# Making kv·Wo one head per step, with its raw weights loaded from another queue

### Which function is being tuned?

```python
q, k, v = x @ Wq.T + bq, x @ Wk.T + bk, x @ Wv.T + bv        # x: layernorm of (4, 1024, 512)
sq, sk = elu(q) + 1, elu(k) + 1                              # 16 query heads, 4 key heads, D = 128
kv = einsum('bhsd,bhse->bhde', sk, v)                        # per batch and key head
attn = einsum('bhsd,bhde->bhse', sq, kv) / (sq . sk.sum(s) + 1e-6)
y = x0 + layernorm(attn.reshape(b, s, 2048) @ Wo.T)
# then a mixture of experts: choose 4 of 32 experts per token, experts, shared expert
out = y + layernorm(routed(layernorm(y)) + shared(layernorm(y)))
```

### Which lines change?

Head j of a group is made in another place of the four steps: head 0 behind the output of step 0, head 1 ahead of the output of step 1, head 2 behind it, head 3 at the very start of step 2. Heads 1, 2 and 3 go to `ka_ps`, head 0 to `kb_ps`. The raw piece of Wo is loaded by ScalarE's queue, one per step, three pieces ahead; the high and low parts are made over all four steps. The output waits for each head's block by itself, and ScalarE's copy of head 3 waits for the single buffer alone (`t_ms`). On VectorE, `choose` is moved behind the step's `queries` (the min-add).

```diff
@@ SyncE
             def load_wo(k):
-                if k < 4 * G * NCH // 2:
-                    sp.wait_ge(p_wo, max(k - 1, 0))
-                    sp.dma_start(raw[:, k % 2, :], d["wo"][k % H, :, :]).then_inc(in_wo[k % 2], 16)
+                sp.dma_start(raw[:, k % 2, :], d["wo"][k, :, :]).then_inc(in_wo[k % 2], 16)
...
-                    if makes(n):
-                        load_wo(made(n) * HPG + 2)        # t == 0; + 3 at t == 1
...
-                    if makes(n + 1):
-                        load_wo(made(n + 1) * HPG)        # t == 3
-                        load_wo(made(n + 1) * HPG + 1)
@@ GpSimd
+                if t == 1 and makes(n):
+                    wo_low(made(n) * HPG + 2)
                 if live(s):
                     products(s)
...
-                if t == 0 and makes(n):
-                    wo_low(made(n) * HPG + 2)
-                if t == 1 and makes(n):
-                    wo_low(made(n) * HPG + 3)
+                if t >= 1 and makes(n):
+                    wo_low(made(n) * HPG + t + 2)
...
-                if t == 3 and makes(n + 1):
-                    wo_low(made(n + 1) * HPG)
-                    wo_low(made(n + 1) * HPG + 1)
@@ ScalarE
+            def load_wo(k):
+                if k < HPG * G * NCH // 2:
+                    act.wait_ge(p_wo, k - 1)
+                    act.dma_start(raw[:, k % 2, :], d["wo"][k % H, :, :]).then_inc(in_wo[k % 2], 16)
...
                 if j == 3:
-                    act.wait_ge(t_out, TPC * n)
+                    act.wait_ge(t_ms, n)
...
+                if t == 2 and makes(n):
+                    state_high(n, 3, ka_ps)
                 if live(s):
                     queries(s)
-                if t == 0 and makes(n):
-                    state_high(n, 0, ka_ps)
+                if makes(n):
+                    load_wo(made(n) * HPG + t + 3)
                 if t == 1 and makes(n):
-                    state_high(n, 2, kb_ps)
+                    state_high(n, 1, ka_ps)
+                    wo_high(made(n) * HPG + 3)
...
                 if t == 0 and makes(n):
-                    state_high(n, 1, kb_ps)
+                    state_high(n, 0, kb_ps)
                 if t == 1 and makes(n):
-                    wo_high(made(n) * HPG + 3)
-                    state_high(n, 3, ka_ps)
+                    state_high(n, 2, ka_ps)
...
+                if t != 1 and makes(n):
+                    wo_high(made(n) * HPG + t + 2)
@@ VectorE
+                if t == 2 and makes(n):
+                    state_low(n, 3, ka_ps)
+                if m is not None and t == 2:
                     sum_keys(m)
...
-                    if g == 3 and t >= 1:
-                        choose(e1, t - 1)
...
                 if live(s):
                     queries(s)
...
+                    state_low(n, 1, ka_ps)                # t == 1
+                if e1 is not None and g == 3 and t >= 1:
+                    choose(e1, t - 1)
@@ TensorE
-                if t == 0 and makes(n):
-                    pe.wait_ge(d_ml, made(n) * HPG + HPG)
...
+                    if t == 0 and makes(n):
+                        pe.wait_ge(d_ml, made(n) * HPG + j + 1)      # in output, per head
...
+                if t == 2 and makes(n):
+                    pe.wait_ge(d_ml, made(n) * HPG + 3)
+                    make(n, 3, ka_ps)
                 if live(s):
                     query(s)
...
                 if t == 1 and makes(n):
-                    pe.wait_ge(d_ml, made(n) * HPG + 2)
-                    make(n, 2, kb_ps)
+                    pe.wait_ge(d_vl, tiles)
+                    pe.wait_ge(a_ks, tiles // TPB)
+                    pe.wait_ge(d_xt, keys_before(n + 1))
+                    make(n, 1, ka_ps)
...
-                    make(n, 1, kb_ps)                     # t == 0, behind the output
+                    pe.wait_ge(d_ml, made(n) * HPG)
+                    make(n, 0, kb_ps)
                 if t == 1 and makes(n):
-                    pe.wait_ge(d_xt, keys_before(n + 1))
-                    make(n, 3, ka_ps)
+                    pe.wait_ge(d_ml, made(n) * HPG + 2)
+                    make(n, 2, ka_ps)
```

More of the change, by code:

```diff
@@ L379, in slot @@
                         load_res(e, 1)
-                    if makes(n):
-                        load_wo(made(n) * HPG + 3)
                     if n < NCH * G and not makes(n):
@@ L384, in slot @@
                 if t == 2:
-                    if makes(n):
-                        keep_m(n)
                     if n + 1 < NCH * G and not makes(n + 1):
@@ L392, in slot @@
                         sp.dma_start(rows(x1, e), acc[:, :, :]).then_inc(st_mid, 16)
+                if t == 2 and makes(n):
+                    keep_m(n)
                 if n < G - 1 and t >= 1:
@@ L442, in wo_low @@
             def wo_low(k):
+                if k >= HPG * G * NCH // 2:
+                    return
                 pool.wait_ge(a_wo, k + 1)
@@ L627, in prep @@
                     wo_high(1)
+                    load_wo(2)
                     keep_key_sum(0)
@@ L648, in slot @@
                     keys_high(m)
-                if t == 0 and makes(n):
-                    wo_high(made(n) * HPG + 2)
                 if c < NCH and (g, t) in ((3, 2), (3, 3)):
@@ L670, in slot @@
                         wq_high(i)
-                if t == 3 and makes(n + 1):
-                    wo_high(made(n + 1) * HPG)
-                    wo_high(made(n + 1) * HPG + 1)
+                if t != 1 and makes(n):
+                    wo_high(made(n) * HPG + t + 2)
                 if e1 is not None and (g, t) in ((1, 3), (2, 3)):
@@ L999, in slot @@
                     count_earlier(e2)
-                if t == 0 and makes(n):
-                    state_low(n, 0, ka_ps)
                 if t == 1 and makes(n):
-                    state_low(n, 2, kb_ps)
+                    state_low(n, 1, ka_ps)
+                if e1 is not None and g == 3 and t >= 1:
+                    choose(e1, t - 1)
                 if m is not None and t == 3:
@@ L1008, in slot @@
                 if t == 0 and makes(n):
-                    state_low(n, 1, kb_ps)
+                    state_low(n, 0, kb_ps)
                 if t == 1 and makes(n):
-                    state_low(n, 3, ka_ps)
+                    state_low(n, 2, ka_ps)
                 if live(s - 1):
@@ L1187, in slot @@
                     if makes(n):
-                        pe.wait_ge(d_ml, made(n) * HPG + 3)
+                        pe.wait_ge(d_ml, made(n) * HPG + 1)
                     turn_norm(e1, 2, kb_ps)
@@ L1220, in slot @@
                     pe.wait_ge(a_ks, m // TPB)
-                    if makes(n):
-                        pe.wait_ge(d_ml, made(n) * HPG + 1)
                     turn(m)
```

### What does the profiler show before the change?

One profiled execution on the slowest core, in us unless ns is written; L12 is line 12 of the kernel. 1 busy time (PEld: TensorE's weight loads), 2 busy tenths in 40 slices (PEclk: granted clock), 3 DMA queues, 4 the chain that ended last, 5 costly groups with the idle time before them and its releaser, 6 DMA issues. The chain is left out here.

```text
span 2055.9 us, 26948 instructions
## 1 busy us (share of the span) xinstructions
PE 1787.9 (87%) x8617; PEld 1473.8 (72%) x8617; DVE 1255.2 (61%) x2482; ACT 684.6 (33%) x1192; POOL 811.0 (39%) x649
## 2 busy tenths in 40 slices
PE   5877779997899998899998898942899969999996
PEld 4656668876788786677787676831799958888875
DVE  4444436565567666657657666452678846666666
ACT  2332323332332233333223332210455534333331
POOL 1223322225324325423415426143677743444443
PEclk9999889998999999999999999975899989999998
DMA  5345577435555544445545475310899961232222
GB/s 167 135 149 198 200 275 269 175 140 191 193 197 183 188 159 161 157 168 215 180 167 184 168 260 167 120 48 23 288 326 318 319 231 51 80 95 83 65 67 82
DMA packets 137951, 351.69 MB, mean 171 GB/s; under 512 B 26462, under 2 KB 37614, under 8 KB 126328
## 3 DMA queue, kind: packets, MB, share of 16 engines
q1 hardware_dynamic: 108664, 321.68, 44.6%
q10 hardware_dynamic: 8704, 16.78, 2.1%
q0 software_dynamic: 20480, 11.94, 2.1%
HBM read 254.53 MB, written 151.00 MB: 197 GB/s over the span
## 5 line engine op out<-in xcount | busy, mean ns | idle before, releaser
L452 POOL TENSOR_TENSOR a_q_exp<-a_sq,a_ksum 128x512 f32<-128x512 f32 x128 | 164.6, 1286 | 598.0 <-DVE a_sq L745 598.0
L66 PE MATMUL a_out_ps<-a_mo,a_st 128*128 128x512 f32 x512 | 214.1, 418 | 21.8 <-DVE a_st L763 21.7
L68 PE MATMUL a_out_ps<-a_mo,a_st 128*128 128x512 f32 x512 | 208.7, 408 | 0.0
L67 PE MATMUL a_out_ps<-a_mo,a_st 128*128 128x512 f32 x512 | 208.6, 407 | 0.0
L66 PE MATMUL a_q_ps<-a_wq,a_xq 128*128 128x512 f32 x512 | 203.4, 397 | 3.7 <-POOL a_wq L439 3.7
L67 PE MATMUL a_q_ps<-a_wq,a_xq 128*128 128x512 f32 x512 | 202.5, 395 | 0.0
L68 PE MATMUL a_q_ps<-a_wq,a_xq 128*128 128x512 f32 x512 | 201.8, 394 | 0.0
L1579 POOL DMA_INDIRECT s_got<-expert_rows,s_slot x128 | 148.4, 1159 | 116.1 <-DVE s_slot L1738 59.4
L751 DVE TENSOR_REDUCE a_norm<-a_q_exp 128x4 f32<-128x512 f32 x128 | 87.7, 685 | 151.4 <-POOL a_q_exp L452 151.4
L578 ACT ACTIVATE a_q_exp<-a_q_ps 128x512 f32<-128x512 f32 x128 | 76.5, 597 | 264.9 <-PE a_q_ps L68 253.0
L745 DVE SCALAR_TENSOR_TENSOR a_sq<-a_q_exp,a_sq 128x512 f32<-128x512 f32 x128 | 88.0, 687 | 89.0 <-ACT a_sq L580 88.5
(11 more groups left out here) (236 smaller groups left out, 4609.4 us busy)
## 6 DMA issues: line engine op xcount, KB each, us to landing
a_wq<-wq_split SPq DMA_DIRECT2D x56, 1024.0 KB, 6.9
kv_wo_split<-a_mo SPq DMA_DIRECT2D x16, 1536.0 KB, 5.6
a_mo<-kv_wo_split SPq DMA_DIRECT2D x16, 1536.0 KB, 8.2
x_turned_split<-a_xt SPq DMA_DIRECT2D x32, 512.0 KB, 2.9
a_xq<-x_turned_split SPq DMA_DIRECT2D x32, 512.0 KB, 5.3
a_raw<-in_wo SPq DMA_DIRECT2D x64, 256.0 KB, 5.2
slot_rows<-a_x_res SPq DMA_DIRECT2D x8, 2048.0 KB, 12.6
e_x_in<-slot_rows SPq DMA_DIRECT2D x32, 512.0 KB, 6.1
```

The lines of the kernel that those rows point to most:

```text
L66: pe.matmul(out, lhs[0], rhs[0], start=first, stop=False, skip_group_check=True)
L67: pe.matmul(out, lhs[0], rhs[1], start=False, stop=False, skip_group_check=True)
L68: return pe.matmul(out, lhs[1], rhs[0], start=False, stop=last, skip_group_check=True)
L452: pool.tensor_tensor(tokens(q_exp[:, :]), tokens(sq[:, s % 2, :]), ksum[:, b % 2, g * D:(g + 1) * D].rearrange("p (a d) -> p a d", a=1).to ...
```

### How long did it take before?

| | us |
|---|---|
| median of 3 runs (lowest, highest) | 2052.11 (2049.19, 2053.46) |
| profiled execution, its own time | 2057.65 |
| its span | 2055.9 |
| TensorE busy | 1787.9 (87%) |
| VectorE busy | 1255.2 (61%) |
| GpSimd busy | 811.0 (39%) |
| ScalarE busy | 684.6 (33%) |

### What was predicted before the run?

TensorE was taken as the limit in the attention phase, with waits for Wo's blocks and the slow clock behind them removable. 2052 - 92 of gains + 14 of new waits = 1974 us, between 1945 and 2008.

### What happened to the run time?

Change in run time: -2.6%.

| | before, us | after, us |
|---|---|---|
| median of 4 runs each | 2051.06 | 2000.39 |
| lowest, highest | 2049.19, 2053.46 | 1993.96, 2000.92 |
| span of the profiled execution | 2055.9 | 1999.0 |
| TensorE busy in it | 1787.9 | 1773.2 |
| mean granted clock | 0.938 | 0.948 |

The change makes the kernel faster: 50.7 us, a ratio of 0.9736 with an interval of 0.9705 to 0.9767. The forecast was 1974 us, with a range of 1945 to 2008. So the sign is right and the time is in the range, but 78 us of gain were forecast and 51 came. The profiled execution of the kernel before is some 4 us longer than the slowest of its timed runs, so the two profiles differ by 57 us where the medians differ by 51.

The account below looks back on a forecast made before the run.

Parts of the forecast that it names:

- the squeeze: Attention phase: four blocks in two steps with two raw buffers make TensorE wait for one block's chain; named waits 91 us.
- 28 us from chunk 0: Chunk 0, which took 183 us at granted clock 0.89: expected gain from spreading the blocks and loading earlier, 28 us.
- 26 each from chunks 2 and 4: Chunks 2 and 4, which make blocks: expected gain 26 us each; chunk 2 took 181 us before.
- 12 from chunk 6: Chunk 6, which has no keys' work to fill its steps: expected gain 12 us.
- 14 us of new waits: Taken off the gain: head 3 for head 2's split, head 1 for the turned tile's low part, group 1's queries behind statistics.
- The 155 us that were thought possible: Length a block-making chunk could come down to: chunk 1's 144 us plus 11 us for the blocks' own matmuls.
- the prediction's strongest way to the other side: ScalarE and GpSimd, waiting in order, stall queries behind late raw pieces: 6 us in 16 groups, about 2060 us; slower 0.04.
- The routing choice: Moving it behind the queries' min-add gives a few microseconds at most; not counted in the forecast.

### Why was the prediction right in direction and 27 us too high in gain?

**The waits were forecast rightly, their cause only in part.** The prediction said that TensorE waits for the parts of one block (raw load, high and low part, product, split) because four blocks are squeezed into two steps. The waits were there, but the squeeze isn't what had to go: with the blocks left in their old places and only the loads issued earlier, by ScalarE, the kernel took 1996.1 us, all of the gain. The main cause is that the raw pieces of Wo were asked for too late, above all in chunk 0, where 41.3 of the 57 us between the two profiles were won. The kernel before issued the pieces of heads 0 and 1 at the end of the very step that splits them. In chunk 0 they landed 5.7 us later, and TensorE stood 7.98, 7.76 and 5.56 us for them in three groups; with the loads issued earlier in the same queue, these waits were 0.53 us each.

The queue has a second part. In chunk 0 it also carries stores of 2 MB of zeros, and a piece issued behind two of them landed after 13.3 us, on ScalarE's queue beside them after 5.4. So the ingredients replace each other: a piece that is asked for early needs a queue without the zeros ahead of it (1996.1 us), or new places of the blocks, which leave it the time (1996.4 us with the loads on SyncE's queue). A single ingredient gave 34 of some 57 us: the earlier issue alone on SyncE's queue 2019.0 us, the new places without it 2019.4, against 2053. The other queue without the earlier issue wasn't run; that it wouldn't cure the three largest waits is argued from the 5.7 and 5.4 us, which are nearly the same. The prediction took the change as one and didn't ask which part was needed.

**The terms were mis-sized.** The forecast took 28 us from chunk 0, 26 each from chunks 2 and 4, 12 from chunk 6, and set 14 us of new waits against them. Measured, by the same loads in both traces: 41.3, 12.1, 12.8, and 9.4 us *lost*.

- Chunk 0 was too low. From 104 us on, TensorE's waits in it fell from 50.2 to 16.6 us, and the same 717 recorded matmuls were busy for 160.2 us and not 167.8, at a granted clock of 0.94 and not 0.90. The 155 us that were thought possible came from chunk 1, and chunk 0 has less for TensorE to do: it was busy for 137.6 of chunk 0's 149 us after.
- Chunks 2 and 4 were too high, as they were taken from the difference to a chunk that makes no blocks, and not from their own waits. Chunk 2 had only 20.7 us of waits to lose (sum of those on TensorE's timeline), and with the change it has 11.9; most of the rest of its 12.1 us is clock (the same 905 recorded matmuls 190.2 us and not 194.7, at 0.97 and not 0.94). Two of the new waits, 3.66 us each, lie in group 1: one for the turned tile's low part, which VectorE makes behind the second normalization's statistics, and one because ScalarE stood in order at its own load. That second one is close to the prediction's strongest way to the other side, ScalarE and GpSimd stalling in order behind late pieces; it came once in each of chunks 2, 4 and 6 and not in all 16 groups. With the load moved behind the copy of head 1, it fell from 3.66 to 0.38 us.
- Chunk 6 had the wrong sign. It has no keys' work to fill a step, so a step is shorter, and heads 1, 2 and 3, which now share one bank of PSUM, wait for each other's split: 12.5 of 16.4 us of waits on TensorE, against 12.9 in all before. The other 6 us are clock: the same 683 recorded matmuls were busy for 153.65 us and not 147.76, at a granted clock of 0.93 and not 0.97; some 3 of them need not come from the places (see the last section). That the new places cost here is shown by the runs: 175 to 180 us in all kernels that have them, 168 to 171 in all that don't. That the shared bank does it is read from the names of the waits; no run with two banks was made.
- The new waits were too low at 14 us. From chunk 0 to chunk 6, TensorE's waits for the split of the block made before sum to 21.1 us, and two kinds that were there before grew: those of the output for the turned queries from 7.0 to 17.1 us, those of the queries for Wq's low part from 3.7 to 10.1. Together this is 38 us. Those for Wq all lie in chunk 0, where GpSimd now makes a low part of Wo in step 3 ahead of those of Wq.

That the time came out within the range is in part luck: with 28 us from chunk 0 it would have been some 2014 us, above the range's 2008 (an estimate: the 2000.4 measured and the 13 us that this chunk gave beyond the forecast). One sum of the prediction doesn't come out either: 16 waits of 6 us on top of its 1974 give 2070 us, and not the 2060 of its way to the other side.

Chunk 6 before (first row) and after (second), cut at the same loads, with length, busy time of TensorE, its weight loads, VectorE, ScalarE and GpSimd, granted clock and DMA:

```profile
1068.40:1229.00 160.60, 147.76 (x683) 119.32 (x682) 108.91 (x259) 56.47 (x104) 66.00 (x54) 0.97 0.54 197
```

```profile
1002.00:1172.00 170.00, 153.65 (x683) 123.69 (x682) 104.62 (x264) 55.31 (x102) 66.24 (x52) 0.93 0.50 181
```

**The routing choice** was said to give a few microseconds at most. It gave none: with the choice back in its old place the kernel took 1992.7 us against 2000.4, and the wait before head 3 in the last group of chunk 6 was 2.16 us and not 3.68; in the changed kernel the choice stands ahead of the split that head 3 waits for. The intervals of the two overlap, so only "no gain" is shown, not a cost.

### What carries over to other kernels?

Before moving work about to hide a wait, ask first when the late operand was asked for and what stands ahead of it in its queue: an earlier load on another engine's queue, a few lines, gave here all that the larger rearrangement gave (1996.1 us). Gains of parts that cure the same wait don't add, so size each stage by the waits in that stage, not by its distance to a stage without the work. An engine that waits for a free buffer before it issues a load stands there, and its later copies with it: put the issue behind the copies that others wait for (here one wait of TensorE fell from 3.66 to 0.38 us).

### What did the runs show of the hardware that wasn't expected?

Two things. With the loads issued earlier, SyncE's first issue behind 4 MB of stores took 4.26 us and its 256 KB landed after 13.3 us, while ScalarE's issues beside the same stores took 0.34 and 0.38 us and landed after 5.4 and 5.8.

And the clock after the routing logits (32 matmuls of 128x32) isn't the same each time for the same code. In chunk 3 of the kernel with the old places and ScalarE's loads, the output matmuls behind them ran at the lower of the two clock levels (granted clock 0.50 from 684 to 688 us, which is 1.2 GHz; 0.63 us each where 0.39 is usual; TensorE's timeline):

```profile
679.70 4.18 PE L1128 MATMUL a_kb_ps<-a_gate,a_xt_norm 128*128 128x32 f32 x32
683.69 0.77 PE L66 MATMUL a_out_ps<-a_mo,a_st 128*128 128x512 f32 x1
684.26 0.63 PE L67 MATMUL a_out_ps<-a_mo,a_st 128*128 128x512 f32 x1
```

In chunk 3 of the changed kernel they didn't. The stretch in that chunk was 109.1 us in the one and 105.8 in the other, with the same 2.58 us of waits, so one such fall costs some 3 us (an estimate from these two). The clock also fell behind the logits in chunk 6 of the changed kernel (0.63 us each from 1138 us on) and not in that of the kernel before, so by this estimate some 3 of that chunk's 6 us of clock have this cause, and not the waits. In the two kernels with new places and SyncE's loads it didn't fall there, and chunk 6 still took 177.5 and 175.4 us. What decides it, the runs don't show.
